# Moving two elementwise products of a merged recurrence pipeline from VectorE to GpSimd

## The chip, the cores and the metric

The kernel runs on one core of a Trainium2 chip. The metric is the device time of one execution in microseconds (us); the smaller the better. Engines are named as in the profile: PE is TensorE, DVE is VectorE, ACT is ScalarE, POOL is GpSimd, SP is SyncE.

## The reference

The input x has 8 sequences of 512 steps and 128 channels, all float32. Four residual blocks follow one another: a windowed attention, a gated feed-forward, a time mix (RWKV-like), and the same feed-forward again.

```python
x = x + attn_a(layernorm(x))
x = x + ffn(layernorm(x))
x = x + attn_b(layernorm(x))     # the time mix
x = x + ffn(layernorm(x))
```

The change lies in the time mix. Per channel and sequence it keeps a running maximum pp, a numerator aa and a denominator bb:

```python
p = max(pp, u + k_t); e1 = exp(pp - p); e2 = exp(u + k_t - p)
wkv_t = (e1 * aa + e2 * v_t) / (e1 * bb + e2 + 1e-9)
p2 = max(w + pp, k_t); e1b = exp(w + pp - p2); e2b = exp(k_t - p2)
aa, bb, pp = e1b * aa + e2b * v_t, e1b * bb + e2b, p2
out = (sigmoid(r) * wkv) @ W_o.T
```

The feed-forward is a recurrence over the 8 sequences: `c = f * c + i * g` with three gates that read c, and a last product of the final c.

## The kernel before, in words

Channels stand on the 128 partitions; one sequence b is a tile of 128 x 512. Most of the time goes into the attention and the first feed-forward, which the change does not touch. The time mix and the second feed-forward pass are one block, `mix_and_second_pass`, a software pipeline written out by hand. `turns()` gives 15 turns, j = 0 to 14; in turn j each engine works on up to eight sequences at once, one for each stage: b0 = j has the output of the first feed-forward added to the residual, b1 = j - 1 and b6 = j - 6 go through a layer norm, b2 = j - 2 gets its k and v and the running maximum, b3 = j - 3 the exponentials and the scans, b4 = j - 4 the ratio and the gate, b5 = j - 5 the residual addition, b7 = j - 7 the step of the second feed-forward's recurrence. A stage whose index lies outside 0 to 7 is left out of the turn.

Each engine runs its own list in the order of the code, in order, and waits on semaphores; nothing reorders the work. In one turn VectorE's list is, with its names here and lines of the profile:

- the denominator's scan bb of b3 (L1572), the residual addition of b5 (L1577),
- den = e1 * bb of b3 (L1582), ratio: num = num * den of b4 (L1587), gate of b4 (L1590),
- guard of norm 3 for b1 (L314), den+ : den = den + e2 + 1e-9 of b3 (L1596),
- the running maximum, d2 and d1 of b2 (L1601, L1606, L1609), guard of norm 4 for b6 (L314),
- the numerator's scan aa of b3 (L1617), the first half of the step's products of b7 (L1275, L1278, L1281),
- the reciprocal of den of b3 (L1624), the scale of norm 3 for b1 (L1331), the second half of the products of b7 (L1275, L1278, L1281), the scale of norm 4 for b6 (L1331).

GpSimd's list in one turn is ev = e2b * v of b3 (L1533), the residual addition of b0 (L1537), part0 = e2 * v of b3 (L1543), the roots of the two norms (L319), part1 = e1 * aa of b3 (L1551) and num = part0 + part1 of b3 (L1556). A ratio of b4 thus uses a num and an inverted den that were made at the end of the turn before.

TensorE's list in one turn is the first feed-forward's output of b0 (L1404, L1405), the centring product of norm 3 for b1 and of norm 4 for b6 (L298), k and v of b2 (L1396, L1397), the sums of norm 3 (L308), half a step of b7 (L1194, L1202), the sums of norm 4 (L308), r of b3 (L1396, L1397), the other half step (L1194, L1202), the two spreads (L1325) and the output product of b4 (L1447). Norm 3 and norm 4 have a single PSUM bank each, so that the centring product of the next sequence waits for the scale of the sequence before (`TurnNorm.centre`). ScalarE makes the squares and copies of the norms, the norms' diagonals (L1320), the exponentials (L1468, L1469, L1472, L1498, L1499, L1502) and the tanhs (L1249, L1478, L1508).

In this text a turn of VectorE begins with its scan bb. A *seam* t/t+1 is the stretch from the reciprocal in turn t to the scan bb of turn t + 1. At the seams 7/8, 8/9, 9/10 and 10/11 the products of b7 stand between the reciprocal and the scale of norm 4. The centring product of norm 4 in the turn that follows waits for that scale.

Of the kernel before, what the change touches and what calls it, by code (L numbers as in the profile page):

```python
# [22 lines left out]
ALU = mybir.AluOpType  # L23
# [4 lines left out]
B, T = 8, 512  # L28
# [1305 lines left out]
def mix_and_second_pass(m, ff, out_dram):  # L1334
# [6 lines left out]
    def two(area, width=T):  # L1341
        return [scratch(width, area) for _ in range(2)]

    v_sb, gate = two("side"), two("side")
    pp, aa, bb = two("side", T + 1), two("side", T + 1), two("side", T + 1)
# [4 lines left out]
    e1b, e2b, e1, e2 = two("band"), two("band"), two("band"), two("band")  # L1350
    ev, part = scratch(T, "band"), two("band")
    den, num = two("band"), two("band")
# [19 lines left out]
    exp_b, exp_r = sem("mix_carry_weights"), sem("mix_read_weights")  # L1372
    ev_done, aa_done, bb_done = sem("mix_ev"), sem("mix_aa"), sem("mix_bb")
    part0_done, part1_done = sem("mix_e2_v"), sem("mix_e1_aa")
    num_done = sem("mix_numerator")
    den_done = sem("mix_denominator")
    inverted = sem("mix_denominator_inverted")
    ratio, gated = sem("mix_ratio"), sem("mix_gated")
# [4 lines left out]
    def turns():  # L1383

        for j in range(B + 7):
            yield tuple(j - age if 0 <= j - age < B else None for age in range(8))

    with nc.Block() as block:
# [130 lines left out]
        @block.gpsimd  # L1519
        def _(pool):  # L1520
            for k in range(2):
                pool.memset(pp[k][:, 0:1], NEG_INF).then_inc(init, 1)
                pool.memset(aa[k][:, 0:1], 0.0).then_inc(init, 1)
                pool.memset(bb[k][:, 0:1], 0.0).then_inc(init, 1)
            pool.wait_ge(init, 6)
            for b0, b1, b2, b3, b4, b5, b6, b7 in turns():
                if b3 is not None:
                    b, k = b3, b3 % 2
                    pool.wait_ge(exp_b, 2 * b + 2)
                    pool.wait_ge(v_copied, b + 1)  # L1530
                    if b:
                        pool.wait_ge(aa_done, b)
                    pool.tensor_tensor(ev, e2b[k], v_sb[k], ALU.mult).then_inc(ev_done, 1)  # L1533
                if b0 is not None:
                    b = b0
                    pool.wait_ge(h_done, b + 1)
                    pool.tensor_tensor(x[:, b, :], x[:, b, :], ff.out[b % 2], ALU.add).then_inc(h_added, 1)  # L1537
                if b3 is not None:
                    b, k = b3, b3 % 2
                    pool.wait_ge(exp_r, 2 * b + 2)  # L1540
                    if b:
                        pool.wait_ge(num_done, b)
                    pool.tensor_tensor(part[0], e2[k], v_sb[k], ALU.mult).then_inc(part0_done, 1)  # L1543
                if b1 is not None:
                    norm.root(pool, b1)
                if b6 is not None:
                    norm4.root(pool, b6)
                if b3 is not None:
                    b, k = b3, b3 % 2
                    pool.wait_ge(aa_done, b + 1)  # L1550
                    pool.tensor_tensor(part[1], e1[k], aa[k][:, 0:T], ALU.mult).then_inc(part1_done, 1)  # L1551
                    pool.wait_ge(part0_done, b + 1)
                    pool.wait_ge(part1_done, b + 1)
                    if b >= 2:
                        pool.wait_ge(gated, b - 1)
                    pool.tensor_tensor(num[k], part[0], part[1], ALU.add).then_inc(num_done, 1)  # L1556

        @block.vector
        def _(dve):
            for n in range(3):  # L1560
                dve.tensor_scalar(now_w[n], col(("rk", "rv", "rr")[n]), col(("mk", "mv", "mr")[n]), None,
                                  ALU.mult).then_inc(weights_mixed, 1)
            dve.wait_ge(weights_mixed, 3)
            for n in range(3):
                dve.tensor_tensor(before_w[n], col(("rk", "rv", "rr")[n]), now_w[n],
                                  ALU.subtract).then_inc(weights_mixed, 1)
            dve.wait_ge(init, 6)
            for b0, b1, b2, b3, b4, b5, b6, b7 in turns():
                if b3 is not None:
                    b, k = b3, b3 % 2  # L1570
                    dve.wait_ge(exp_b, 2 * b + 2)
                    dve.tensor_tensor_scan(bb[k][:, 1:T + 1], e1b[k], e2b[k], 0.0, ALU.mult,  # L1572
                                           ALU.add).then_inc(bb_done, 1)
                if b5 is not None:
                    b = b5
                    dve.wait_ge(out_done, b + 1)
                    dve.tensor_tensor(x[:, b, :], x[:, b, :], o_ps, ALU.add).then_inc(out_added, 1)  # L1577
                if b3 is not None:
                    b, k = b3, b3 % 2
                    dve.wait_ge(exp_r, 2 * b + 2)  # L1580
                    dve.wait_ge(bb_done, b + 1)
                    dve.tensor_tensor(den[k], e1[k], bb[k][:, 0:T], ALU.mult).then_inc(den_done, 1)  # L1582
                if b4 is not None:
                    b, k = b4, b4 % 2
                    dve.wait_ge(num_done, b + 1)
                    dve.wait_ge(inverted, b + 1)
                    dve.tensor_tensor(num[k], num[k], den[k], ALU.mult).then_inc(ratio, 1)  # L1587
                    dve.wait_ge(ratio, b + 1)
                    dve.wait_ge(gate_done, b + 1)
                    dve.scalar_tensor_tensor(gate[k], gate[k], 1.0, num[k], ALU.add, ALU.mult).then_inc(gated, 1)  # L1590
                if b1 is not None:
                    norm.guard(dve, b1)
                if b3 is not None:
                    b, k = b3, b3 % 2
                    dve.wait_ge(den_done, 2 * b + 1)
                    dve.scalar_tensor_tensor(den[k], e2[k], 1.0e-9, den[k], ALU.add, ALU.add).then_inc(den_done, 1)  # L1596
                if b2 is not None:
                    b, k = b2, b2 % 2
                    old, new = pp[k][:, 0:T], pp[k][:, 1:T + 1]
                    dve.wait_ge(k_done, b + 1)  # L1600
                    dve.tensor_tensor_scan(new, col("td").broadcast_to([128, T]), k_ps, NEG_INF, ALU.add,  # L1601
                                           ALU.max).then_inc(maximum, 1)
                    dve.wait_ge(maximum, b + 1)
                    if b:
                        dve.wait_ge(args_r, 2 * b)
                    dve.scalar_tensor_tensor(d2, k_ps, col("tf"), old, ALU.add, ALU.subtract).then_inc(d2_done, 1)  # L1606
                    if b:
                        dve.wait_ge(args_b, 2 * b)
                    dve.scalar_tensor_tensor(d1, old, col("td"), k_ps, ALU.add, ALU.subtract).then_inc(d1_done, 1)  # L1609
                if b6 is not None:  # L1610
                    norm4.guard(dve, b6)
                if b3 is not None:
                    b, k = b3, b3 % 2
                    dve.wait_ge(ev_done, b + 1)
                    if b >= 2:
                        dve.wait_ge(part1_done, b - 1)
                    dve.tensor_tensor_scan(aa[k][:, 1:T + 1], e1b[k], ev, 0.0, ALU.mult,  # L1617
                                           ALU.add).then_inc(aa_done, 1)
                if b7 is not None:
                    gate_pass.products(dve, b7, 0)  # L1620
                if b3 is not None:
                    b, k = b3, b3 % 2
                    dve.wait_ge(den_done, 2 * b + 2)
                    dve.reciprocal(den[k], den[k]).then_inc(inverted, 1)  # L1624
                if b1 is not None:
                    norm.scale(dve, b1)
                if b7 is not None:
                    gate_pass.products(dve, b7, 1)
                if b6 is not None:
                    norm4.scale(dve, b6)  # L1630
            for b in range(B):
                dve.wait_ge(last_tanh, b + 1)
                dve.tensor_tensor(x[:, b, :], x[:, b, :], ff.out[b % 2], ALU.add).then_inc(last_added, 1)
# [78 lines left out]
```

## Time and profile before

| what | value |
|---|---|
| median of 3 runs | 1435.34 us (1434.82 to 1445.29) |
| the profiled execution | 1438.44 us, of which the span of the profile is 1436.6 us |
| busy in the span | PE 1120.8 us, DVE 1174.2, ACT 1170.1, POOL 1140.8 |

The merged pipeline begins at about 1223 us of the span and ends with it. Busy times over the whole span are mostly those of the attention. For this change only the turns of the pipeline count: which engine waits there, and behind what.

### The profile page before, as it was taken

The numbers are of one execution on the slowest core, as the hardware profiler recorded it, in microseconds if no ns is written. First come the engines' busy times: TensorE is split into PE (matmuls) and PEld (weight loads), VectorE is DVE, ScalarE is ACT, GpSimd is POOL, SyncE is SP. The second block draws the span as 40 slices with busy tenths as digits, with TensorE's granted clock in tenths as the row PEclk, the third lists the DMA queues.
The fourth block names the chain that finished last, engine by engine and source line by source line (L and its number), as shares of the span: only waits on it lengthen the run. The fifth ranks groups of instructions, "written<-read, shape, count | busy, mean of one in ns | idle before, by whom it ended". The sixth has DMA issues, their size and how long they took to land. (4 is left out here: it accounts for less than half of the span.)

```text
span 1436.6 us, 21069 instructions
## 1 busy us (share of the span) xinstructions
PE 1120.8 (78%) x8022; PEld 463.7 (32%) x8022; DVE 1174.2 (82%) x1345; ACT 1170.1 (81%) x939; POOL 1140.8 (79%) x602
## 2 busy tenths in 40 slices
PE   6777866697688759876975887598778879778987
PEld 3223201133123313221321233133223767334564
DVE  5666879898989989898989898898999854276963
ACT  1878899999999999999999999999998423355753
POOL 5998999999999999999999999999997001254430
PEclk8889988999889999998999899999979979898999
DMA  2233451144215313511542153126215300000001
GB/s 85 37 63 63 89 125 46 31 102 91 50 35 131 65 43 68 126 47 30 127 95 51 34 126 67 46 42 152 69 25 109 77 10 0 0 1 0 1 1 59
DMA packets 191605, 86.77 MB, mean 60 GB/s; under 512 B 177552, under 2 KB 178576, under 8 KB 188688
## 3 DMA queue, kind: packets, MB, share of 16 engines
q1 hardware_dynamic: 191312, 84.37, 26.4%
q8 instruction: 64, 1.05, 0.3%
q0 software_dynamic: 192, 1.05, 0.3%
q14 instruction: 37, 0.30, 0.1%
HBM read 45.26 MB, written 40.11 MB: 59 GB/s over the span
## 5 line engine op out<-in xcount | busy, mean ns | idle before, releaser
L979 POOL TENSOR_TENSOR diff<-table 128x976 f32<-128x976 f32 (+15 forms) x512 | 1034.1, 2064 | 37.8 <-PE psum L581 24.9
L712 ACT ACTIVATE diff<-diff,posb 128x1952 f32<-128x1952 f32 (+15 forms) x512 | 934.3, 1904 | 20.5 <-DVE diff L878 18.1
L581 PE MATMUL psum<-diff,outw 128*32 128x512 f32 (+15 forms) x4096 | 566.1, 629 | 182.6 <-ACT diff L712 182.1
L878 DVE TENSOR_TENSOR diff<-table,psum 128x976 f32<-128x976 f32 (+15 forms) x512 | 577.5, 1150 | 44.7 <-PE psum L581 44.5
L581 PEld LDWEIGHTS psum<-diff,outw 128*32 128x32 f32 x4096 | 85.0, 112 | 374.5 <-ACT diff L712 346.1
L498 PEld LDWEIGHTS psum<-weights,band 128*128 128x128 f32 x512 | 96.7, 237 | 204.9 <-issue 147.2
L498 PE MATMUL psum<-weights,band 128*128 128x128 f32 x512 | 133.0, 353 | 36.7 <-DVE side L826 26.5
L743 DVE COPY stage<-psum 128x512 f32<-128x512 f32 x128 | 87.7, 685 | 24.8 <-PE psum L581 24.7
L826 DVE COPY side<-psum 128x512 f32<-128x512 f32 x112 | 76.3, 682 | 7.1 <-PE psum L498 7.0
L319 POOL TENSOR_TENSOR diff<-diff,weights 128x4 f32<-128x4 f32 x8 | 8.6, 1086 | 89.5 <-DVE diff L314 89.5
L319 POOL TENSOR_TENSOR band<-band,weights 128x4 f32<-128x4 f32 x16 | 23.1, 1442 | 65.9 <-DVE band L314 65.9
L519 PEld LDWEIGHTS psum<-side,value 128*8 128x8 f32 x2048 | 56.6, 105 | 35.8 <-issue 33.0
L519 PE MATMUL psum<-side,value 128*8 128x64 f32 x2048 | 65.8, 287 | 1.3 <-ACT side L686 1.2
L1249 ACT ACTIVATE diff<-psum,table 128x256 f32<-128x256 f32 x96 | 38.1, 472 | 31.6 <-PE psum L1202 30.9
L542 PE MATMUL psum<-xn,comb 128*128 128x512 f32 x92 | 58.2, 724 | 1.9 <-PEq L181 1.9
L578 PE MATMUL psum<-mask_rows,mask_sel 4*128 4x64 bf16 x128 | 25.9, 202 | 42.9 <-ACT diff L712 42.5
L777 DVE TENSOR_REDUCE stat<-band 128x16 f32<-128x1024 f32 x28 | 55.3, 1976 | 0.0
L1194 PE MATMUL psum<-xn,table 128*128 128x256 f32 x192 | 48.7, 394 | 2.9 <-DVE xn L1331 1.5
L578 PEld LDWEIGHTS psum<-mask_rows,mask_sel 4*128 4x128 bf16 x128 | 11.8, 92 | 111.5 <-ACT diff L712 102.6
L1202 PE MATMUL psum<-diff,table 128*128 128x256 f32 x192 | 47.1, 383 | 0.0
L298 PE MATMUL psum<-residual,weights 128*128 128x512 f32 x64 | 38.3, 702 | 9.7 <-DVE xn L1331 9.7
L314 DVE TENSOR_SCALAR band<-psum 128x4 f32<-128x4 f32 x16 | 2.6, 161 | 49.9 <-PE psum L308 49.9
(153 smaller groups left out, 1204.9 us busy)
## 6 DMA issues: line engine op xcount, KB each, us to landing
logit_scratch<-stage SPq DMA_DIRECT2D x512, 64.0 KB, 2.0
band<-logit_scratch SPq DMA_DIRECT2D x56, 256.0 KB, 5.0
table<-logit_scratch SPq DMA_DIRECT2D x32, 192.0 KB, 3.9
value_scratch<-side SPq DMA_DIRECT2D x64, 64.0 KB, 2.0
residual<-logit_scratch SPq DMA_DIRECT2D x16, 256.0 KB, 4.7
value<-value_scratch SPq DMA_DIRECT2D x8, 512.0 KB, 3.7
xn<-logit_scratch SPq DMA_DIRECT2D x16, 256.0 KB, 4.8
residual<-xT SPq DMA_DIRECT2D x2, 1024.0 KB, 8.0
```

The source lines that it names most:

```text
L498: mm = pe.transpose(turn_ps[:, g % 2, k * 128:(k + 1) * 128], band[:, W - 1 - i:3 * W - 1 - i, i], col("ident"))
L519: mm = pe.matmul(weighed_ps(v, b)[32 * h:32 * h + HS, tc * W:(tc + 1) * W], value[:, b * TC + tc, h * HS:(h + 1) * HS], bandT[:, :, r], st ...
L542: return pe.matmul(bank, comb[:, u % HG, :], xn[:, u // HG * BU + b, PAD:], start=True, stop=True)
L581: mm = pe.matmul(logit_ps[32 * b:32 * b + 32, q % 2, t0:], outw[:, d, :], diff[:, (SLOTS * u + s) % RING, b, t0:], start=False, stop=(d == ...
L712: act.activation(v, v, ACT.Gelu, bias=posb[:, s:s + 1]).then_inc(gelu_done, 1)
L743: dve.tensor_copy(stage[:, q % 2, :], logit_ps[:, q % 2, :]).then_inc(staged, 1)
L777: dve.tensor_reduce(sums[:, i], wpart[:, :, i].rearrange("p w i -> p i w"), AX_X, ALU.add).then_inc(summed, 1)
L826: dve.tensor_copy(flat(bandT[:, 4 * g:4 * g + 4, :]), turn_ps[:, g % 2, :]).then_inc(turned_out, 1)
L878: dve.tensor_tensor(diff[:, n % RING, 0:nb, t0:], table[:, u % 2, 0:nb, PAD + t0 - s:TP - s], own_ps[u % 2][:, :, t0:], ALU.subtract).then ...
L979: pool.tensor_tensor(diff[:, n % RING, nb:, t0:], table[:, u % 2, nb:, PAD + t0 - s:TP - s], table[:, u % 2, nb:, PAD + t0:], ALU.subtract ...
L1194: pe.matmul(self.zbank[k][g], self.m["col"](name), self.m["xn"][:, b, PAD + k * self.HALF:PAD + (k + 1) * self.HALF], start=(g != 1), stop ...
L1202: mm = pe.matmul(self.zbank[k][g], self.ff.rec[g], self.state[b % 2][:, self.half(k)], start=False, stop=True, skip_group_check=True)
```

## The change

In the pipeline, den = e1 * bb of b3 and the ratio of b4 leave VectorE's list and are put into GpSimd's. The ratio stands first in GpSimd's turn, ahead of ev; den stands behind ev, ahead of the residual addition of b0. VectorE keeps den+, the reciprocal and the gate. Buffers are the same. GpSimd's ratio waits for the reciprocal of the turn before, and its den waits for the scan bb of the same turn.

```diff
@@ the list of GpSimd @@
             for b0, b1, b2, b3, b4, b5, b6, b7 in turns():
+                if b4 is not None:
+                    b, k = b4, b4 % 2
+                    pool.wait_ge(inverted, b + 1)
+                    pool.wait_ge(num_done, b + 1)
+                    pool.tensor_tensor(num[k], num[k], den[k], ALU.mult).then_inc(ratio, 1)
                 if b3 is not None:
                     b, k = b3, b3 % 2
                     pool.wait_ge(exp_b, 2 * b + 2)
...
                     pool.tensor_tensor(ev, e2b[k], v_sb[k], ALU.mult).then_inc(ev_done, 1)
+                    pool.wait_ge(exp_r, 2 * b + 2)
+                    pool.wait_ge(bb_done, b + 1)
+                    if b >= 2:
+                        pool.wait_ge(ratio, b - 1)
+                    pool.tensor_tensor(den[k], e1[k], bb[k][:, 0:T], ALU.mult).then_inc(den_done, 1)
@@ the list of VectorE @@
                 if b5 is not None:
                     b = b5
                     dve.wait_ge(out_done, b + 1)
                     dve.tensor_tensor(x[:, b, :], x[:, b, :], o_ps, ALU.add).then_inc(out_added, 1)
-                if b3 is not None:
-                    b, k = b3, b3 % 2
-                    dve.wait_ge(exp_r, 2 * b + 2)
-                    dve.wait_ge(bb_done, b + 1)
-                    dve.tensor_tensor(den[k], e1[k], bb[k][:, 0:T], ALU.mult).then_inc(den_done, 1)
                 if b4 is not None:
                     b, k = b4, b4 % 2
-                    dve.wait_ge(num_done, b + 1)
-                    dve.wait_ge(inverted, b + 1)
-                    dve.tensor_tensor(num[k], num[k], den[k], ALU.mult).then_inc(ratio, 1)
                     dve.wait_ge(ratio, b + 1)
                     dve.wait_ge(gate_done, b + 1)
                     dve.scalar_tensor_tensor(gate[k], gate[k], 1.0, num[k], ALU.add, ALU.mult).then_inc(gated, 1)
```

GpSimd around the seam 7/8 before: the roots of turn 7, part1 (L1551), num (L1556), then ev (L1533) and part0 (L1543) of turn 8, and its roots.

```order
L319 TENSOR_TENSOR band<-band,weights 128x4 x2
L1551 TENSOR_TENSOR band<-band,side 128x512
L1556 TENSOR_TENSOR band<-band 128x512
L1533 TENSOR_TENSOR band<-band,side 128x512
L1543 TENSOR_TENSOR band<-band,side 128x512
```

The same place after the change: part1 is L1561, num L1566, the ratio L1531, ev L1538, den L1543, part0 L1553.

```order
L319 TENSOR_TENSOR band<-band,weights 128x4 x2
L1561 TENSOR_TENSOR band<-band,side 128x512
L1566 TENSOR_TENSOR band<-band 128x512
L1531 TENSOR_TENSOR band<-band 128x512
L1538 TENSOR_TENSOR band<-band,side 128x512
L1543 TENSOR_TENSOR band<-band,side 128x512
L1553 TENSOR_TENSOR band<-band,side 128x512
```

Between num and ev now stands the ratio, and between ev and part0 stands den. In turn 11, where b3 has run out, the ratio stands alone.

VectorE at the same seam before: the second half of the products (L1275 to L1281), the scale of norm 4 (L1331), then turn 8 with the scan bb (L1572, which this list calls SCALAR_TENSOR_TENSOR), the residual addition (L1577), den (L1582), ratio (L1587), gate (L1590) and the guard (L314).

```order
L1275 SCALAR_TENSOR_TENSOR diff<-diff 128x256
L1278 SCALAR_TENSOR_TENSOR diff<-diff 128x256
L1281 SCALAR_TENSOR_TENSOR diff<-diff 128x256
L1331 TENSOR_TENSOR xn<-xn,psum 128x512
L1572 SCALAR_TENSOR_TENSOR side<-band 128x512
L1577 TENSOR_TENSOR residual<-residual,psum 128x512
L1582 TENSOR_TENSOR band<-band,side 128x512
L1587 TENSOR_TENSOR band<-band 128x512
L1590 SCALAR_TENSOR_TENSOR side<-side,band 128x512
L314 TENSOR_SCALAR band<-psum 128x4
```

After the change the scan bb is L1582, the residual addition L1587, the gate L1592 and den+ L1598.

```order
L1281 SCALAR_TENSOR_TENSOR diff<-diff 128x256
L1331 TENSOR_TENSOR xn<-xn,psum 128x512
L1582 SCALAR_TENSOR_TENSOR side<-band 128x512
L1587 TENSOR_TENSOR residual<-residual,psum 128x512
L1592 SCALAR_TENSOR_TENSOR side<-side,band 128x512
L314 TENSOR_SCALAR band<-psum 128x4
L1598 SCALAR_TENSOR_TENSOR band<-band 128x512
```

Two instructions between the residual addition and the gate are gone; nothing else on VectorE changes its place. The lists of TensorE and ScalarE are the same as before.

## Rows read from the trace of the kernel before

**Rows 1.** Waits of DVE, 1223 to 1436 us: total, times, longest.
```profile
DVE band L314 <- PE psum L308: 49.9, 14, 8.1
```

**Rows 2.** The chain that ended last, turns 4 and 7/8: start, us, what.
```profile
1273.06 0.80 PE psum L308 x8
...
1331.88 3.26 DVE band L1624
...
1335.69 0.33 DVE diff L1275
...
1336.82 0.61 DVE xn L1331
...
1342.09 0.79 PE psum L308 x8
```

**Rows 3.** DVE in order of time, turns 5 and 8 to 10.
```profile
1289.69 0.16 DVE L314 TENSOR_SCALAR band<-psum 128x4 f32<-128x4 f32 x1 [3.77 <-PE psum L308]
...
1339.83 0.68 DVE L1582 TENSOR_TENSOR band<-band,side 128x512 f32<-128x512 f32 x1
1340.43 0.68 DVE L1587 TENSOR_TENSOR band<-band 128x512 f32<-128x512 f32 x1
...
1342.91 0.16 DVE L314 TENSOR_SCALAR band<-psum 128x4 f32<-128x4 f32 x1 [1.08 <-PE psum L308]
...
1362.44 0.16 DVE L314 TENSOR_SCALAR band<-psum 128x4 f32<-128x4 f32 x1 [0.50 <-PE psum L308]
...
1375.15 0.15 DVE L314 TENSOR_SCALAR band<-psum 128x4 f32<-128x4 f32 x1
```

**Rows 4.** POOL in order of time: end of turn 5, and seam 7/8.
```profile
1287.01 1.26 POOL L1543 TENSOR_TENSOR band<-band,side 128x512 f32<-128x512 f32 x1
1289.93 1.40 POOL L319 TENSOR_TENSOR band<-band,weights 128x4 f32<-128x4 f32 x1 [1.65 <-DVE band L314]
...
1332.97 1.27 POOL L1556 TENSOR_TENSOR band<-band 128x512 f32<-128x512 f32 x1
1334.19 1.27 POOL L1533 TENSOR_TENSOR band<-band,side 128x512 f32<-128x512 f32 x1
```

**Rows 5.** All engines in order of time, turn 4 and seam 9/10, DVE and POOL together.
```profile
1267.19 1.96 POOL L1537 TENSOR_TENSOR residual<-residual,table 128x512 f32<-128x512 f32 x1 [0.19 <-ACT table L1478]
...
1268.19 1.50 DVE L1582 TENSOR_TENSOR band<-band,side 128x512 f32<-128x512 f32 x1
...
1269.11 1.71 POOL L1543 TENSOR_TENSOR band<-band,side 128x512 f32<-128x512 f32 x1
...
1269.62 1.75 DVE L1587 TENSOR_TENSOR band<-band 128x512 f32<-128x512 f32 x1
...
1367.15 1.28 POOL L1533 TENSOR_TENSOR band<-band,side 128x512 f32<-128x512 f32 x1
...
1368.03 0.69 DVE L1275 SCALAR_TENSOR_TENSOR diff<-diff 128x256 f32<-128x256 f32 x1
```

**Rows 6.** PE in order of time: centring products L298 and one L1447, idle before in brackets.
```profile
1266.83 1.71 PE L298 MATMUL psum<-residual,weights 128*128 128x512 f32 x2 [2.56 <-DVE xn L1331]
...
1280.06 1.29 PE L1447 MATMUL psum<-side,table 128*128 128x512 f32 x2 [2.05 <-ACT side L1508]
...
1337.56 1.10 PE L298 MATMUL psum<-residual,weights 128*128 128x512 f32 x2 [0.28 <-DVE xn L1331]
...
1354.49 1.10 PE L298 MATMUL psum<-residual,weights 128*128 128x512 f32 x2 [1.14 <-DVE xn L1331]
...
1370.26 1.10 PE L298 MATMUL psum<-residual,weights 128*128 128x512 f32 x2 [1.73 <-DVE xn L1331]
...
1382.62 1.10 PE L298 MATMUL psum<-residual,weights 128*128 128x512 f32 x2 [1.76 <-DVE xn L1331]
```

**Rows 7.** Windows of PE: stretch, its length, PE busy, granted clock, DMA.
```profile
1267.00:1271.00 4.00, 4.00 (x6) 0.57 0.03 6
...
1337.00:1341.00 4.00, 3.72 (x9) 1.00 0.00 0
```

## The prediction

> **What bounds the pipeline now.** I read the waits of VectorE first. In the merged block nearly all its waiting stands before one line, the guard, a tiny operation on the sums that TensorE makes: 49.9 us in 14 waits [rows 1]. So VectorE's list is not what is late in the middle of a turn. Single turns show the same: before the guard it stood idle 3.77 us in turn 5, 1.08 us in turn 8 and 0.50 us in turn 9; only in turn 10 it came late, with no wait [rows 3]. The two instructions that leave VectorE, den and ratio, stand just ahead of that wait, 0.68 us each by their rows, about 0.65 us from one start to the next [rows 3].
>
> Then the chain of waits. At the seam 7/8 it runs through VectorE: the reciprocal (3.26 us), the second half of the products, the scale of norm 4 at 1336.82, and from there to TensorE's centring product at 1337.56 [rows 2, 6]. TensorE then works without a break of note through k, v and the sums until 1342.88, the end of the last sums [rows 2], and the guard comes right behind. The rows of TensorE at 1354.49, 1370.26 and 1382.62 name the same releaser, the scale on VectorE, with 1.14, 1.73 and 1.76 us of idle before them [rows 6]. So at the four seams from 7/8 to 10/11 whatever delays the scale of norm 4 delays the turn, one for one; between scale and guard VectorE has time to spare.
>
> **What is removed.** Eight den and eight ratio. If they were all on the path, they would give 16 x 0.65 = 10.4 us. They stand in front of the guard, so in turns 3 to 9 they only lengthen its wait: worth 0. In turn 10 the guard came late; the most that can come back there is the pair, 1.3 us. What bounds it is TensorE's sums of that turn, of which I have no row; and den+ of that turn will still meet part0 on the memory port (below). I take 0.4 us, ends 0 and 1.3.
>
> **What is added to GpSimd.** Two more products per turn at 1.27 us, the duration of num and ev on this engine [rows 4]. By throughput this is free: with seven operations of 1.27 us and two roots of 1.4 us it has at most 11.7 us of work in a turn [rows 4], and from guard to guard it was 19.5 us in turn 9 and 12.7 us in turn 10 [rows 3]. What matters is where they stand. Before, num ended at 1334.24 and ev followed at once, 1334.19 to 1335.46, beside the reciprocal [rows 4]. After, the ratio stands between them and has to wait for the end of the reciprocal, 1331.88 + 3.26 = 1335.14 [rows 2]. So ratio and ev both run behind the reciprocal, which is exactly where VectorE's products of b7 run.
>
> **What an overlap costs.** The trace shows it. At seam 9/10 ev ran from 1367.15 to 1368.43 and the first product, started at 1368.03, took 0.69 us, where the same line takes 0.33 at the seam 7/8 by the chain, which leaves out some 0.08 of overlap with the instruction before: a stall of 0.3, and it ended 0.29 us after ev [rows 2, 5]. In turn 4 four operations met, and they went strictly by turns. GpSimd's addition ended at 1269.15; den, started at 1268.19, ended at 1269.69 (0.54 later); part0, started at 1269.11, ended at 1270.82 (1.13 later); the ratio, started at 1269.62, ended at 1271.37 (0.55 later) [rows 5]. So a VectorE operation with two operands in SBUF and a GpSimd operation exclude each other for the whole instruction, and a GpSimd operation that is waiting goes ahead of VectorE's next one. The scale has one operand in PSUM, and I take it as not held up.
>
> The Trainium skill says this as a rule (SBUF — State Buffer, "Who interferes with whom"): a VectorE instruction with two SBUF inputs contends with a GpSimd instruction that reads SBUF, whoever issues first takes the shared ports for the whole instruction, and the loser blocks fully. The rows just named agree with it; taken as proportional sharing instead, the product's stall of 0.3 us and the alternation in turn 4 would not come out. The same notes warn (Perfetto Trace Analysis, "Optimizing Scalar/DVE Operations") that moving work between these two engines might not help, since they share a port; no row here contradicts that.
>
> **The sum at the seams.** Seam 7/8: the ratio starts 0.08 us after the reciprocal, 1335.22, and ends at 1336.49; the first product ends 0.29 later, 1336.78, where it ended at 1335.69 + 0.33 = 1336.02: +0.76. ev, queued behind the ratio, now goes ahead of the second product and ends 1.13 later, 1337.91; the second product ends 0.29 later still, 1338.20. Before, it took half of the 0.80 us from 1336.02 to the scale at 1336.82, some 0.40 [rows 2]. So +0.76 + (1.13 + 0.29 - 0.40) = +1.78. The third product is free, since den waits for the scan bb. Seam 8/9 has the same order on both engines: +1.78. Seam 9/10 has no scale of norm 3 between the reciprocal and the first product, so that one slips through and then ratio and ev each block one of the next two: 2 x 1.42 for two operations that took 0.80 together, less the 0.30 that ev costs already [rows 5]: +1.74. Seam 10/11 has a ratio, but no ev, as b3 has run out: 1.42 - 0.40 = +1.02. Together 6.3 us; less the 0.4 of turn 10, 5.9. The low end of this: if ev does not get in ahead of the second product, each seam costs one block, 0.76 + 0.76 + (1.42 - 0.40 - 0.30) + 1.02 = 3.3, less 1.3 is 2.0.
>
> In turns 4 to 7 the scan bb and the gate are held up in the same way, by at most two blocks of about 1.1 us; the two operations that left give back 1.3, and VectorE idled before the guard there (3.77 us in turn 5 [rows 3]). Worth 0.
>
> **What is late next: TensorE's clock.** The seams now leave TensorE idle longer: 0.28 + 1.78 = 2.1 us, 1.14 + 1.78 = 2.9, 1.73 + 1.74 = 3.5, and 1.76 + 1.02 = 2.8. After 1.76 us or less the centring product took 1.10 us; after 2.56 us it took 1.71, and after 2.05 us (with little work before) the output product too was slow [rows 6]. The granted clock is 0.57 in the window behind the gap of 2.56 and 1.00 in the window behind the gap of 0.28 [rows 7], that is a good part of it at 1.2 GHz and all at 2.4. The price: from centring product to the sums of norm 3 it was 1273.06 - 1266.83 = 6.23 us in turn 4 and 1342.09 - 1337.56 = 4.53 in turn 8 [rows 2, 6], so 1.7 us a fall. Ends: none or four falls, 0 to 6.8. I take two of four, 3.4, as three gaps lie beyond 2.56 but the earlier falls had emptier stretches before them.
>
> **Sum.** 5.9 + 3.4 = +9.3 us. The profiled execution took 1438.44 us (a span of 1436.6 and 1.8 around it, which the change leaves alone), which would become 1447.7; it stands 3.1 us above the median of the runs. On the median, 1435.34 + 9.3 = 1444.6.
>
> **Rivals.**
> - *The blocks without the clock.* TensorE stays at 2.4 GHz, as after every gap up to 1.76 us. Then +5.9: 1441.2. Against it: the gaps get longer than any that stayed without a fall.
> - *VectorE is the bound after all.* Should the products slip past the blocks and the chain of a turn run through VectorE's whole list, up to 10.4 us come back: 1424.9. For it: at all four seams the chain enters TensorE from VectorE [rows 6]. Against it: 49.9 us of waiting before the guard [rows 1].
> - *GpSimd gets late for the roots, over 1% slower.* Before, part0 ended at 1288.27 in turn 5 and the root began at 1289.93 [rows 4]; the two products with their blocks eat that 1.66 us up almost to the end. If the five products of turns 4 to 7 each take 1.7 us, as part0 did in turn 4 [rows 5], in place of 1.27, GpSimd is 2.2 us later. From about 0.9 us beyond the guard (an estimate) this delays the diagonals on ScalarE, which stand ahead of its exponentials, on the chain of these turns: some 1.3 us in each of four turns, 5.2, on top of 6.3 and of four falls, 6.8. Together 18.3: 1453.6.
>
> The change plainly does what it says: the lists show both products moved.
>
> **How the numbers follow.** The forecast 0.60, the blocks alone 0.22, VectorE as the bound 0.06, late roots 0.12. The range takes in the low end of the blocks without falls (+2.0, 1437.3) and four falls with all blocks (6.3 + 6.8 = 13.1, 1448.4), and a little for the spread of the runs: 1437 to 1450. The two outer rivals are left out. About 1%, 14.4 us, is what a measurement of this kernel can tell from no change. A gain of over 1% no case gives (0.01); over 1% slower comes with late roots, less the part of it that stays below, and a little from the forecast's upper edge: 0.11; the rest, 0.88, is within 1%.
>
> **What would show it.** Right: at the seams 7/8 to 9/10 the products' rows are stretched to 1 us or more where ratio and ev run, the scale of norm 4 ends some 1.8 us later against the reciprocal, and the gaps before L298 are 2 us and longer; some L298 rows behind them take 1.71. The wait before the guard grows or stays in turns 4 to 9. Wrong: products at 0.3 to 0.4 us with the ratio beside them; a chain that goes through GpSimd's den or its roots in turns 4 to 7; or a total wait before the guard that shrinks with a shorter span.

## The result, and the profile after

The changed kernel takes 1445.86 us (median of 19 runs, 1434.38 to 1456.46), the kernel before 1440.12 us (19 runs, 1426.02 to 1445.29). The ratio is 1.0071, with a 95% interval of 1.0045 to 1.0097: slower by 0.7%, some 10 us. The ratio is taken over the fast runs alone and is not the quotient of the two medians, which stand 5.7 us apart.

The profiled execution took 1445.19 us; its span of 1443.3 us is 6.7 us longer than the one before. That difference mixes two things. What lies ahead of the merged pipeline varies from run to run: the pipeline began at 1223.47 us of the span before, at 1218.06 us after, and at 1214.74 us in a second profile of the changed kernel. The pipeline alone, from its first row on VectorE to the end of the last residual addition, grew from 210.69 to 222.76 us, by 12.1 us; the second profile gave 222.75. The experiments below are therefore read from the pipeline, above all from the stretch behind the guard of norm 4 in turn 7, which was 104.69 us before and is 117.06 us after.

The wait before the guard did not shrink by what left VectorE; it grew from 49.9 us [rows 1]. Waits of DVE after the change (total, times, longest):

```profile
DVE band L314 <- PE psum L308: 61.3, 15, 7.9
```

The chain that ended last at the seam 7/8 after the change (start, us, what; L1626 is now the reciprocal):

```profile
1326.17 3.26 DVE band L1626
1329.44 0.55 DVE xn L1331
1329.98 1.09 DVE diff L1275
1331.08 1.41 DVE diff L1278
...
1332.55 0.30 issue
1332.86 0.69 DVE xn L1331
1333.68 1.10 PE psum L298 x2
```

The reciprocal is as long as before, but the first product takes 1.09 us in place of 0.33 and the second 1.41 [rows 2]. GpSimd at the same place, in order of time (num L1566, ratio L1531, ev L1538, den L1543):

```profile
1327.26 1.28 POOL L1566 TENSOR_TENSOR band<-band 128x512 f32<-128x512 f32 x1
1329.52 1.28 POOL L1531 TENSOR_TENSOR band<-band 128x512 f32<-128x512 f32 x1 [0.98 <-DVE band L1626]
1330.76 1.44 POOL L1538 TENSOR_TENSOR band<-band,side 128x512 f32<-128x512 f32 x1
1334.81 1.09 POOL L1543 TENSOR_TENSOR band<-band,side 128x512 f32<-128x512 f32 x1 [2.61 <-issue]
```

The ratio waits 0.98 us for the reciprocal, where ev ran before [rows 4]; the first product ends 0.28 us after the ratio (1331.08 against 1330.80), the second 0.28 us after ev. TensorE's centring products behind the four seams, with the idle before them in brackets:

```profile
1333.68 1.10 PE L298 MATMUL psum<-residual,weights 128*128 128x512 f32 x2 [2.11 <-DVE xn L1331]
...
1352.45 1.10 PE L298 MATMUL psum<-residual,weights 128*128 128x512 f32 x2 [2.97 <-DVE xn L1331]
...
1371.60 2.05 PE L298 MATMUL psum<-residual,weights 128*128 128x512 f32 x2 [3.41 <-DVE xn L1331]
...
1387.57 1.91 PE L298 MATMUL psum<-residual,weights 128*128 128x512 f32 x2 [2.46 <-DVE xn L1331]
```

They answer to the last four of [rows 6]: gaps of 0.28, 1.14, 1.73 and 1.76 us have become 2.11, 2.97, 3.41 and 2.46. The clock behind them, in windows (stretch, length, busy time of PE, PEld, DVE, ACT, POOL, then granted clock, DMA share and GB/s):

```profile
1371.00:1378.00 7.00, 6.41 (x14) 4.54 (x15) 5.03 (x5) 1.27 (x3) 2.76 (x2) 0.54 0.00 0
1352.00:1358.00 6.00, 5.55 (x9) 2.41 (x10) 6.00 (x6) 1.07 (x2) 2.94 (x2) 0.72 0.01 3
1387.00:1392.00 5.00, 4.43 (x11) 2.96 (x12) 1.63 (x3) 1.07 (x2) 0.00 (x0) 0.66 0.00 0
1333.00:1339.00 6.00, 5.32 (x19) 2.94 (x20) 3.45 (x4) 1.66 (x3) 2.77 (x2) 1.00 0.00 0
```

Behind the first gap (1333) the clock is full; behind the other three a good part of the window runs at 1.2 GHz. In what follows, a turn in which this happens has had a *fall* of the clock, and a VectorE operation that is held up until a GpSimd operation ends has met a *block*. Cut at the guards of norm 4 and the centring products of norm 4, the stretch reads as follows in every profile (us; a seam is from guard to centring product, a turn from there to the next guard):

| kernel | seam 7/8 | turn 8 | 8/9 | turn 9 | 9/10 | turn 10 | 10/11 | turn 11 | stretch |
|---|---|---|---|---|---|---|---|---|---|
| before | 8.09 | 8.84 | 8.09 | 7.95 | 7.82 | 4.89 | 7.47 | 4.51 | 104.69 |
| after | 9.92 | 8.84 | 9.93 | 9.64 | 9.51 | 7.42 | 8.55 | 6.21 | 117.06 |
| ratio alone moved | 10.86 | 10.54 | 10.86 | 9.64 | 9.51 | 4.51 | 8.55 | 4.51 | 116.02 |
| den alone moved | 8.09 | 8.84 | 8.08 | 7.95 | 7.82 | 4.97 | 7.46 | 4.51 | 104.77 |
| after, filler on TensorE | 9.93 | 8.84 | 9.92 | 7.94 | 9.51 | 4.51 | 8.56 | 4.51 | 110.75 |
| before, ev waits | 9.80 | 8.83 | 9.80 | 9.65 | 9.62 | 7.47 | 7.49 | 4.51 | 114.21 |
| ev ahead of the ratio | 9.05 | 8.84 | 9.17 | 9.64 | 8.89 | 4.51 | 8.56 | 6.00 | 111.69 |
| ratio behind the scan | 8.08 | 8.84 | 8.10 | 8.26 | 7.81 | 5.53 | 7.46 | 4.51 | 105.62 |

After against before: the seams cost 1.83 + 1.84 + 1.69 + 1.08 = 6.44 us, the turns 1.69 + 2.53 + 1.70 = 5.92 us.

### The profile page after: what moved, and what is told of

Same layout as the page of the kernel before. It is cut to its first block and busy times, and to the rows that moved or that the text cites. A ratio compares the mean times of both kernels' runs of the same rounds, so it can differ in the third digit from the quotient of the medians.

```text
span 1443.3 us, 21069 instructions
## 1 busy us (share of the span) xinstructions
PE 1122.1 (78%) x8022; PEld 463.9 (32%) x8022; DVE 1175.8 (81%) x1329; ACT 1170.3 (81%) x939; POOL 1164.3 (81%) x618
## 5 line engine op out<-in xcount | busy, mean ns | idle before, releaser
L314 DVE TENSOR_SCALAR band<-psum 128x4 f32<-128x4 f32 x16 | 2.6, 162 | 61.3 <-PE psum L308 61.3
L298 PE MATMUL psum<-residual,weights 128*128 128x512 f32 x64 | 38.9, 710 | 15.8 <-DVE xn L1331 15.8
```

## The experiments

The theory: at the seams the ratio and ev exclude VectorE's products, and the longer gaps make TensorE's clock fall. Rivals: the handing over of den or the ratio between the engines is late, or GpSimd simply has too much to do. Where a kernel was timed only once, its profile is compared and not its time; "us" below is the stretch of the table unless something else is named.

**The ratio alone on GpSimd.** Den goes back to VectorE's list (with a wait for the ratio of two sequences before, which uses the same buffer). The cut is against the kernel before.

```diff
-                    dve.wait_ge(num_done, b + 1)
-                    dve.wait_ge(inverted, b + 1)
-                    dve.tensor_tensor(num[k], num[k], den[k], ALU.mult).then_inc(ratio, 1)
...
+                    pool.wait_ge(inverted, b + 1)
+                    pool.wait_ge(num_done, b + 1)
+                    pool.tensor_tensor(num[k], num[k], den[k], ALU.mult).then_inc(ratio, 1)
```

> Only the ratio goes to GpSimd; den stays on VectorE. Measured by the stretch from the guard of norm 4 in turn 7 to the end of the last row, which is 104.7 us before the change and 117.1 after it. Theory (blocks on the shared memory port at the seams, and the clock falls behind them): the ratio still holds ev back until the end of the reciprocal, so all four seams keep their stretched products and the stretch is 116 to 118 us. Rival (the hand-over of den from VectorE to GpSimd and back makes the turns late): most of the loss goes, 105 to 109 us.

Measured: 116.02 us. The ratio alone brings the cost; den is not needed for it, and without den the first two seams are even longer, 10.86 us. GpSimd in order of time at the seam 7/8 shows why: with den gone, nothing holds part0 (L1548) back, and it is a third operation among the products. That the stretch lies in the expected range is in part luck: the seams cost 8.3 us, more than in the change, and the clock 3.4 us, less, with two falls in place of three.

```profile
1325.64 1.27 POOL L1531 TENSOR_TENSOR band<-band 128x512 f32<-128x512 f32 x1 [0.99 <-DVE band L1628]
1326.87 1.45 POOL L1538 TENSOR_TENSOR band<-band,side 128x512 f32<-128x512 f32 x1
1328.28 1.44 POOL L1548 TENSOR_TENSOR band<-band,side 128x512 f32<-128x512 f32 x1
```

**Den alone on GpSimd.** The same move the other way round: den's six lines as in the change, the ratio left on VectorE.

```diff
-                    dve.tensor_tensor(den[k], e1[k], bb[k][:, 0:T], ALU.mult).then_inc(den_done, 1)
...
+                    pool.tensor_tensor(den[k], e1[k], bb[k][:, 0:T], ALU.mult).then_inc(den_done, 1)
```

> Only den goes to GpSimd; the ratio stays on VectorE. Theory: ev runs beside the reciprocal again, no product at the seams is stretched, no gap before the centring product of norm 4 is longer than before, and the stretch is 104 to 105.5 us. Rival (the added work on GpSimd, or den's hand-over, is the cost): 109 to 117 us.

Measured: 104.77 us, all seams as before to 0.01 us. Neither den's work on GpSimd nor its hand-over costs anything at the seams or in the turns beyond 0.08 us. GpSimd's ev (L1533) stands beside the reciprocal again, and the first product has its short duration:

```profile
1328.20 1.27 POOL L1533 TENSOR_TENSOR band<-band,side 128x512 f32<-128x512 f32 x1
```

```profile
1325.79 3.35 DVE L1624 RECIPROCAL band<-band 128x512 f32<-128x512 f32 x1
1329.06 0.63 DVE L1331 TENSOR_TENSOR xn<-xn,psum 128x512 f32<-128x512 f32 x1
1329.60 0.41 DVE L1275 SCALAR_TENSOR_TENSOR diff<-diff 128x256 f32<-128x256 f32 x1
```

The 0.6 us a turn that left VectorE bring nothing either, as they stood before the guard.

**The wait without the move.** The kernel before; GpSimd waits for the reciprocal ahead of ev.

```diff
             for b0, b1, b2, b3, b4, b5, b6, b7 in turns():
+                if b4 is not None:
+                    pool.wait_ge(inverted, b4 + 1)
                 if b3 is not None:
```

> The kernel before, with nothing moved; GpSimd only waits for the reciprocal before ev. Theory: ev alone then meets the products at the seams 7/8, 8/9 and 9/10 and costs one block each, 0.76 + 0.76 + 0.7 = 2.2 us, so the stretch is 106.9 us; 1.7 to 2.9 us more if one gap is now long enough for a fall of the clock (the one at 9/10, some 2.4 us), 108.6 to 109.8. Rival (the ratio itself comes too late for the gate when GpSimd makes it): no change, 104.7 us.

Measured: 114.21 us. The direction is the theory's, but the size is missed: I had reckoned with ev alone, and part0 follows it into the same seam (the seams cost 5.2 us together), and there were two falls of the clock, not one at most (4.3 us in turns 9 and 10). VectorE's three products there, in order of time:

```profile
1329.63 1.17 DVE L1275 SCALAR_TENSOR_TENSOR diff<-diff 128x256 f32<-128x256 f32 x1
1330.72 0.41 DVE L1278 SCALAR_TENSOR_TENSOR diff<-diff 128x256 f32<-128x256 f32 x1
1331.17 1.38 DVE L1281 SCALAR_TENSOR_TENSOR diff<-diff 128x256 f32<-128x256 f32 x1
```

The second is free, since part0 waits for ScalarE until 1331.00; the third is blocked. Two blocks again, +1.71 us, with no ratio on GpSimd at all. This run speaks most clearly against a late hand-over: nothing was moved, and a loss of 9.5 us is there, beside 12.4 after the change. The costs come from the place of GpSimd's operations in time.

**Filler on TensorE.** The changed kernel, with two products of no use ahead of the centring product of norm 4 in turns 8 to 11; they leave the data as it is.

```diff
+                if b7 is not None and 1 <= b7 <= 4:
+                    pe.wait_ge(h_done, B)
+                    for _ in range(2):
+                        pe.matmul(h_ps, col("ones_w"), xn[:, 0, PAD:], start=True, stop=True)
                 if b6 is not None:
                     pe.wait_ge(out_added, b6 + 1)
```

> The changed kernel with two products of no use on TensorE ahead of the centring product of norm 4 in turns 8 to 11, some 1.7 us of work in each gap. Theory: the blocks at the seams stay as they are (+6.4 us in four seams), but the granted clock stays at 1.00 behind the gaps, so the stretch is 110 to 111.5 us instead of 117.1. Rival (what is slow behind the gaps is not a matter of idling): about 117 us.

Measured: 110.75 us. The seams are those of the changed kernel to 0.01 us, and turns 9 to 11 are back at 7.94, 4.51 and 4.51 us. So the two terms separate: 6.4 us are blocks, 6.3 us the clock; turn 10 at full clock gives 0.4 back, which makes the 12.4 us in all. TensorE's rows and the window behind the seam 9/10 with filler, to be compared with 2.05 us and 0.54 above:

```profile
1371.66 1.10 PE L298 MATMUL psum<-residual,weights 128*128 128x512 f32 x2 [1.70 <-DVE xn L1331]
```

```profile
1371.00:1376.00 5.00, 4.34 (x23) 3.58 (x23) 5.00 (x5) 2.12 (x5) 2.76 (x2) 1.00 0.00 0
```

**ev ahead of the ratio.** The changed kernel; in GpSimd's turn ev comes first.

```diff
-                    pool.tensor_tensor(num[k], num[k], den[k], ALU.mult).then_inc(ratio, 1)
                 if b3 is not None:
...
                     pool.tensor_tensor(ev, e2b[k], v_sb[k], ALU.mult).then_inc(ev_done, 1)
+                    pool.tensor_tensor(num[k], num[k], den[k], ALU.mult).then_inc(ratio, 1)
```

> The changed kernel with ev put ahead of the ratio in GpSimd's turn. Theory: ev runs beside the reciprocal again and only the ratio meets the products, one block a seam: 0.8 + 0.8 + 0.7 + 1.0 = 3.3 us, less some 0.4 in turn 10. The gaps before the centring product become 1.0, 1.9, 2.4 and 2.8 us; with no fall of the clock the stretch is 107.6 us, with falls at the two longest 111 to 113. Rival (it is the number of operations on GpSimd, not their place): 117 us as after the change.

Measured: 111.69 us. Each seam is down to one block, 0.96, 1.08, 1.07 and 1.09 us against before (4.2 together; I had put 3.3). Turns 9 and 11 had a fall behind gaps of 2.22 and 2.47 us, turn 10 had none behind 2.79. So the range for two falls was met, but not by the two longest gaps. GpSimd has as many operations as in the change, so their number is not the cause.

**The ratio behind the scan.** As the last, but the ratio also waits for the scan bb of its turn, in turn 11 for the residual addition.

```diff
+                    if b3 is not None:
+                        pool.wait_ge(bb_done, b3 + 1)
+                    else:
+                        pool.wait_ge(out_added, b5 + 1)
                     pool.wait_ge(inverted, b + 1)
                     pool.wait_ge(num_done, b + 1)
```

> The changed kernel with ev first and the ratio held until the scan bb (in turn 11 until the residual addition), so that neither meets the products. Theory: the seams are those of the kernel before, the scan bb meets nothing, and turn 10 gains up to 0.4 us: a stretch of 104.2 to 104.8 us and a time that cannot be told from the kernel before. Rival (GpSimd's share of the work is the cost): 109 to 117 us.

Measured: 105.62 us for the stretch, 0.93 longer than before, and 211.65 us for the pipeline, 0.96 longer. The ratio of the times to the kernel before is 1.0032, with an interval of 1.0001 to 1.0063, so the expectation that no difference can be told was narrowly missed; the 1 us of the pipeline lies within that interval. The seams are as before, but I was too hopeful by about 1 us: the gate now has to wait for the ratio, and den+ meets part0, so that in turns 9 and 10 VectorE reaches the guard too late, where the kernel before waited 0.50 us in turn 9 [rows 3]. VectorE in turn 9 (gate L1598, den+ L1604, guard L314):

```profile
1357.07 1.74 DVE L1598 SCALAR_TENSOR_TENSOR side<-side,band 128x512 f32<-128x512 f32 x1 [0.80 <-POOL band L1542]
1358.73 1.75 DVE L1604 SCALAR_TENSOR_TENSOR band<-band 128x512 f32<-128x512 f32 x1
...
1362.96 0.15 DVE L314 TENSOR_SCALAR band<-psum 128x4 f32<-128x4 f32 x1
```

**Filler in the early turns.** The price of the clock led to a further question: turns 1 to 6 of the kernels so far have gaps and slow products too (two of turn 4 stand in [rows 6]). One to three idle products were put into each of these gaps, first in the kernel of the last run and then in the kernel before.

```diff
+            def filler(n):
+                for _ in range(n):
+                    pe.matmul(psum[:, 7, :], col("wo"), ff.state[B % 2], start=True, stop=True)
...
+                if j == 4:
+                    filler(2)
                 if b1 is not None:
                     pe.wait_ge(h_added, b1 + 1)
...
+                filler({1: 2, 2: 2, 3: 1, 4: 1, 5: 1}.get(j, 0))
                 if b1 is not None:
                     norm.spread_out(pe, b1)
+                if j == 6:
+                    filler(3)
                 if b6 is not None:
                     norm4.spread_out(pe, b6)
+                if j in (4, 5):
+                    filler(2)
```

> The kernel of the run before this one, with idle products on TensorE in the gaps of turns 1 to 6 (before the spreads, the output products and the centring product of turn 4). It leaves the data as it was. Theory (the slow products there are falls of the clock behind gaps, and they are on the chain): the merged pipeline from its first row to its last shrinks from 210.7 us to 198 to 206 us, and the time falls by 5 to 12 us, 0.3 to 0.8%. Rival (these gaps do not decide the clock, or the filler delays the products behind it): 209 to 214 us.

> The kernel before, with den and the ratio on VectorE, and the same idle products on TensorE in turns 1 to 6 as in the last run; they leave the data as it was. Theory: the seams are as before (104.7 us from the guard of turn 7 to the end), the merged pipeline takes about 201 us in place of 210.7, and the time falls by 8 to 11 us, 0.5 to 0.8%, more than with the ratio held behind the scan. Rival (the filler's gain needs the shorter list of VectorE): no faster than 207 us for the pipeline.

Measured, with the ratio behind the scan: 1430.38 us, 0.9962 of the kernel before (0.9924 to 0.9999), pipeline 201.92 us. Measured, with VectorE's list as before: 1425.25 us, 0.9920 (0.9892 to 0.9948), pipeline 197.02 us in place of 210.69, and the stretch behind turn 7 unchanged at 104.71. The second pipeline is 4 us shorter than I had expected. This version beats both kernels. From the first row of the pipeline to the guard of norm 4 in turn 7 it takes 92.3 us in place of 106.0, and the granted clock of that stretch is 1.00 in place of 0.86. The rows of TensorE that were slow before (1266.83 with 1.71 us, 1280.06 with 1.29 [rows 6]) now read, idle in brackets:

```profile
1258.45 1.10 PE L298 MATMUL psum<-residual,weights 128*128 128x512 f32 x2 [0.84 <-DVE xn L1331]
...
1269.98 1.10 PE L1458 MATMUL psum<-side,table 128*128 128x512 f32 x2 [0.34 <-ACT side L1519]
```

**The changed kernel again.**

> The changed kernel once more, for another profile. Theory: the four seams repeat to 0.05 us (+1.83, +1.84, +1.69, +1.08 against the kernel before). Which gaps are followed by a fall of the clock may differ from profile to profile, as a gap of 3.41 us was followed by one after the change and by none when the ratio alone was moved. If the gap's length alone decided, the same three turns (9, 10, 11) would fall again, and no other.

Measured: 117.05 us for the stretch. Seams and turns repeat to 0.02 us, and the same three turns fell. This alone would suit a rule by the gap's length; the run with the ratio alone does not, as the last section shows.

## Why the prediction was right or wrong

The mechanism came out step by step. The two instructions that left VectorE are worth nothing outside turn 10, since they stand before the guard: shown for den by its move alone, and for both by the ratio behind the scan, where neither is on VectorE and the stretch is no shorter. Turns 4 to 7, put at nothing, were worth nothing: up to the guard of norm 4 in turn 7 the pipeline took 105.70 us in place of 106.00. The ratio holds ev behind the reciprocal, and both meet the products: the seams cost 1.83, 1.84, 1.69 and 1.08 us, where 1.78, 1.78, 1.74 and 1.02 were forecast. The rule of exclusion carried these numbers: the product ended 0.28 us behind GpSimd's operation (0.29 from the rows before), ev 1.12 us behind the blocked product (1.13). Which resource of the two engines is at issue no run shows. By the Trainium skill (SBUF — State Buffer, "Who interferes with whom") a VectorE instruction with two inputs in SBUF contends with a GpSimd instruction that reads SBUF, over memory ports that the two engines share. The rows shown here agree with that rule. The 0.4 us of turn 10 was also right: with the clock full, as in the run with filler in turns 8 to 11, it took 4.51 us in place of 4.89. The scale, with one operand in PSUM, was not held up (0.55 us, as before).

The step that failed is the clock's term, 3.4 us: two falls in four, 1.7 us each. There were three, and they measured 1.69, 2.91 (7.42 against 4.51 in turn 10, where the window above holds nearly the whole turn at 0.54) and 1.70, together 6.3. The price was read off one turn, and a fall can last longer; the number had been set down from three gaps beyond 2.56 us to two falls, because the earlier falls had emptier stretches before them, and that did not hold here. The gaps were right to 0.1 us in three of four seams and too long by 0.3 in the last.

The forecast of +9.3 us stands against about +10 in the runs (6.5 to 14 by the interval) and +12.1 in the pipeline. The time, 1445.86 us, lies in the range, and within 1.3 us of the forecast 1444.6; so close a match is partly luck. The base, a median of three runs at 1435.34 us, was 4.8 us below the median of nineteen, and the two medians lie closer together than the pipelines do.

A second step failed behind the sum: the weight on no change. I wrote that about 1%, 14.4 us, is what a measurement can tell, and gave 0.88 to within 1%. With 19 runs of each kernel the interval reaches 0.26% to either side, some 3.7 us, and it excludes no change, though the change is less than 1%. A mechanism that adds some 6 us in four known places should have been called slower, if by little.

One reading of the prediction is off without harm. The 19.5 us "from guard to guard" in turn 9 run from the guard of norm 3 in turn 8 to that of norm 4 in turn 9 [rows 3]; between the two guards of norm 4 it was 8.09 + 7.95 = 16.0 us, still more than the 11.7 us of work on GpSimd.

Of the rivals, VectorE as the bound is excluded by the move of den alone and by the ratio behind the scan, the blocks without the clock by the windows, and late roots did not occur: in turn 5 GpSimd still waited 0.72 us for the guard, with 1.65 before [rows 4]. Its root in turn 5 after the change:

```profile
1284.26 1.40 POOL L319 TENSOR_TENSOR band<-band,weights 128x4 f32<-128x4 f32 x1 [0.72 <-DVE band L314]
```

## What to carry to other kernels

Before work is moved between two engines, look at what the moved instruction will hold back on its new engine and what runs on the old engine at that time: here the ratio held back ev, and ev made up 0.6 to 0.9 us of the 1.7 to 1.8 us at each of the first three seams (the change against the run with ev ahead). Where a stage shows gaps on TensorE with slow products behind them, try filler products in the gaps: here they were worth 13.7 us of the pipeline (0.8% of the time), where the change cost 12.1 us of it.

## What was not expected

A gap's length alone does not decide the clock. With the ratio alone moved, a gap of 3.41 us had no fall behind it; after the change, a gap of the same length had the longest fall, the one of turn 10 above. The row of the ratio alone:

```profile
1371.29 1.10 PE L298 MATMUL psum<-residual,weights 128*128 128x512 f32 x2 [3.41 <-DVE xn L1331]
```

Even where the code of the turn and the turns ahead of it is the same, the outcome can differ. The output product of turn 5, first after the change and then in the run with filler in turns 8 to 11 alone, behind gaps of 2.05 and 2.06 us:

```profile
1290.20 2.04 PE L1447 MATMUL psum<-side,table 128*128 128x512 f32 x2 [2.05 <-ACT side L1508]
```

```profile
1294.90 1.10 PE L1451 MATMUL psum<-side,table 128*128 128x512 f32 x2 [2.06 <-ACT side L1512]
```

From the guard of norm 3 in turn 5 to that in turn 6 it took 17.63 us with the fall and 14.96 us without it. What decides it these runs leave open. In the table's profiles, every one of the twenty turns from 8 to 11 behind a gap of up to 2.11 us was at full speed; of the twelve behind longer gaps nine had a fall and three had none. So the clock's term of such a forecast is a count of chances, not a fixed sum.
